# Three full attentions in a decoder kernel: scores of two heads in turn, each contracting over the 64 rows of its half of TensorE's array

### What does this kernel compute?

```python
# cross0: per batch row, 128 queries x 128 keys, 8 heads of 16
scores = jnp.einsum('bthd,bshd->bhts', q, k) / np.sqrt(HEAD_DIM)
scores = jnp.where(src_mask[:, None, None, :] == 0, -jnp.inf, scores)
attn = jax.nn.softmax(scores, axis=-1)
tgt_update = jnp.einsum('bhts,bshd->bthd', attn, v).reshape(b, t, OUT_SIZE)
...
# causal: 16 heads of 8
w = jnp.einsum('bhnd,bhmd->bhnm', q, k) * jax.lax.rsqrt(float(D))
w = jnp.where(mask > 0, w, NEG)
w = jax.nn.softmax(w, axis=-1)
attn = jnp.einsum('bhnm,bhmd->bhnd', w, v)
...
# cross1: 16 heads of 64, one null key and value in front
sim = jnp.einsum('bhid,bhjd->bhij', q, k)
attn = jax.nn.softmax(sim, axis=-1)
out = jnp.einsum('bhij,bhjd->bhid', attn, v)
```

### What was edited?

Heads are scored in pairs. Both heads' matmuls alternate, one contracting over rows 0 to 63 and the other over rows 64 to 127, each into a bank of its own. In `cross0` and `causal` head s of a pass is head `s % 2 * held + s // 2` of the layer, so that the two heads of a pair lie in different halves; `kz` then needs one masked copy per place in a half (4 instead of 8, and 8 instead of 16), and the weights of the values and of the output are reordered on the host. Their score banks become four. `cross1` keeps two banks, and both must be free before a pair is scored.

```diff
+TILE_BANKS = (0, 1, 6, 7)
+def in_tiles(H, dh):
+    held = H // 2
+    return [s % 2 * held + s // 2 for s in range(H)]
+
+    def scores_of_two(h):
+        if before_scores:
+            before_scores(h)
+        if h >= NS:
+            pe.wait_ge(q["scores_used"], h - NS + 2)
+        banks = [ps[:, score_banks[(h + e) % NS], :] for e in range(2)]
+        for e in range(2):
+            pe.matmul(banks[e], mask[0], mask[1], start=True, stop=False)
+        for b in range(QB):
+            tok = slice(b * T, (b + 1) * T)
+            for e in range(2):
+                group, kept = e, h // 2
+                rows = slice(64 * group, 64 * group + 64)
+                ins = pe.matmul(banks[e][:, tok], a["qT"][rows, 0, tok], a["kz"][rows, kept, tok], start=False, stop=(b == QB - 1))
+                if b == QB - 1:
+                    ins.then_inc(q["scores_done"], 1)
...
-    for h in range(NS - 1):
-        scores(h)
+    if tiled:
+        scores_of_two(0)
+    else:
+        for h in range(NS - 1):
+            scores(h)
     for h in range(H):
         if others:
             others(h)
-        if h + NS - 1 < H:
+        if tiled and h % 2 == 0 and h + 2 < H:
+            scores_of_two(h + 2)
+        if not tiled and h + NS - 1 < H:
             scores(h + NS - 1)
         transposed(h)
         if h >= 1:
             weighted(h - 1)
     weighted(H - 1)
...
+def att_tensor_pairs(pe, q, ps, a, H, dh, score_banks, others, before_scores, before_values):
+    def scores(c):
+        before_scores(2 * c)
+        before_scores(2 * c + 1)
+        if c >= 1:
+            pe.wait_ge(q["scores_used"], 2 * c)
+        for b in range(QB):
+            for e in range(2):
+                rows = slice(e * dh, (e + 1) * dh)
+                ins = pe.matmul(ps[:, score_banks[e], b * T:(b + 1) * T], a["qT"][rows, c, b * T:(b + 1) * T],
+                                a["kz"][rows, 2 * c + e, b * T:(b + 1) * T], start=(b == 0), stop=(b == QB - 1))
+                if b == QB - 1:
+                    ins.then_inc(q["scores_done"], 1)
...
+    scores(0)
+    for h in range(H):
+        others(h)
+        if h % 2 and h + 1 < H:
+            scores((h + 1) // 2)
         transposed(h)
         if h >= 1:
             weighted(h - 1)
...
-        a = att_buffers(s, H, dh, G, width)
+        held = 64 // dh if kind != "cross1" else H
+        a = att_buffers(s, H, dh, G, width, held)
...
-                        for h in range(4):
+                        for h in range(2):
                             split(h)
...
-                        if kind != "cross1" and h + 4 < H:
-                            split(h + 4)
+                        if kind != "cross1" and h < held - 2:
+                            split(h + 2)
```

More of the change, by code:

```diff
@@ L748, with att_tensor @@
 ATT_SEMS = "scores_done scores_used probs_ready pt_done pt_used pv_done o_used".split()
-def att_tensor(pe, q, ps, a, H, dh, G, mask, score_banks=(0, 1, 6), others=None, before_scores=None, before_values=None):
-    NS = len(score_banks)
+TILE_BANKS = (0, 1, 6, 7)
+def in_tiles(H, dh):
+    held = H // 2
+    return [s % 2 * held + s // 2 for s in range(H)]
+def att_tensor(pe, q, ps, a, H, dh, G, mask, score_banks=(0, 1, 6), others=None, before_scores=None, before_values=None, tiled=False):
+    NS = len(score_banks)
+    def scores_of_two(h):
[14 more added lines that the diff above has]
+                    ins.then_inc(q["scores_done"], 1)
     def scores(h):
@@ L793, in att_tensor, with transposed, weighted @@
             others(h)
-        if h + NS - 1 < H:
+        if tiled and h % 2 == 0 and h + 2 < H:
+            scores_of_two(h + 2)
+        if not tiled and h + NS - 1 < H:
             scores(h + NS - 1)
+        transposed(h)
+        if h >= 1:
+            weighted(h - 1)
+    weighted(H - 1)
+def att_tensor_pairs(pe, q, ps, a, H, dh, score_banks, others, before_scores, before_values):
[11 more added lines that the diff above has]
+                    ins.then_inc(q["scores_done"], 1)
+    def transposed(h):
+        pe.wait_ge(q["probs_ready"], h + 1)
+        if h >= 2:
+            pe.wait_ge(q["pt_used"], h - 1)
+        for b in range(QB):
+            ins = pe.transpose(ps[:, PT_BANKS[h % 2], b * T:(b + 1) * T], a["prob"][:, h % NPR, b, 0:T], a["ident"][:, :])
+        ins.then_inc(q["pt_done"], 1)
+    def weighted(h):
+        pe.wait_ge(q["pt_used"], h + 1)
+        before_values(h)
+        if h >= 2:
+            pe.wait_ge(q["o_used"], h - 1)
+        bank = ps[:, O_BANKS[h % 2], 0:QB * (dh + 1)].rearrange("p (b d) -> p b d", b=QB)
+        for b in range(QB):
+            ins = pe.matmul(bank[:, b, :], a["pT"][:, h % 2, b * T:(b + 1) * T], a["vo"][:, b, h, :], start=(b == 0), stop=(b == QB - 1))
+        ins.then_inc(q["pv_done"], 1)
+    scores(0)
[3 more added lines that the diff above has]
+            scores((h + 1) // 2)
         transposed(h)
@@ L860, in att_vector, with att_buffers @@
         done += 1
-def att_buffers(s, H, dh, G, width=T):
+def att_buffers(s, H, dh, G, width=T, keys=None):
     return dict(
-        qT=s.sb("qT", [P, H * dh // P, QT]), kz=s.sb("kz", [P, H, QT]), vo=s.sb("vo", [P, QB, H, dh + 1]),
+        qT=s.sb("qT", [P, H * dh // P, QT]), kz=s.sb("kz", [P, keys or H, QT]), vo=s.sb("vo", [P, QB, H, dh + 1]),
         prob=s.sb("prob", [P, NPR, QB, width]), pT=s.sb("pT", [P, 2, QT]), mx=s.sb("mx", [P, 2, QB]),
@@ L1078, in _ @@
                         if now:
-                            att_tensor(pe, q, ps, a, H, dh, G, None, (0, 1), projections, before_scores, before_values)
+                            att_tensor_pairs(pe, q, ps, a, H, dh, (0, 1), projections, before_scores, before_values)
                             projections(H)
@@ L1146, in _ @@
                             mask = (k["identb"][:, :], bc(k["masks"][:, 0:P].unsqueeze(1), [P, QB, P]))
-                        att_tensor(pe, q, ps, a, H, dh, G, mask, before_scores=lambda h: pe.wait_ge(q["kz_ready"], h + 1))
+                        att_tensor(pe, q, ps, a, H, dh, G, mask, TILE_BANKS, before_scores=lambda h: pe.wait_ge(q["kz_ready"], h // 2 + 1), tiled=True)
                         pe.wait_ge(q["o_used"], H // G)
@@ L1262, in others @@
                     def others(h):
-                        if kind != "cross1" and h + 4 < H:
-                            split(h + 4)
+                        if kind != "cross1" and h < held - 2:
+                            split(h + 2)
                         if before:
                             finish_before(h)
-                    att_vector(dve, ch, q, ps, a, H, dh, G, null, (0, 1) if null else (0, 1, 6), others)
+                    att_vector(dve, ch, q, ps, a, H, dh, G, null, (0, 1) if null else TILE_BANKS, others)
             s.barrier()
@@ L2226, in program, with slot_rows, head_columns @@
         quantised_mlp_phase(nc, k, mlp, out)
-def head_rows(H, dh):
-    return (np.arange(P)[:, None] // dh == np.arange(H)[None, :]).astype(np.float32)
+def slot_rows(dh):
+    return (np.arange(P)[:, None] % 64 // dh == np.arange(64 // dh)[None, :]).astype(np.float32)
+def head_columns(H, dh):
+    return np.concatenate([np.arange(h * dh, (h + 1) * dh) for h in in_tiles(H, dh)])
 def chunked(a):
@@ L2276, in layouts @@
     ws, bs = i["L0_xattn_W_src"].T, i["L0_xattn_b_src"]
-    d["c0_w"] = np.concatenate([i["L0_xattn_W_tgt"].T, chunked(ws[:, :C]), chunked(ws[:, C:]), chunked(i["L0_xattn_W_out"].T),
-                                i["L0_xattn_b_tgt"][:, None], bs[:C, None], head_rows(8, 16)], 1)
-    d["c0_rows"] = np.stack([bs[C:], i["L0_xattn_b_out"]])
+    by_tile = head_columns(8, 16)
+    out0 = i["L0_xattn_W_out"].T
+    out0 = np.concatenate([out0[:C], out0[C:][by_tile]], 0)
+    d["c0_w"] = np.concatenate([i["L0_xattn_W_tgt"].T, chunked(ws[:, :C]), chunked(ws[:, C:][:, by_tile]), chunked(out0),
+                                i["L0_xattn_b_tgt"][:, None], bs[:C, None], slot_rows(16)], 1)
+    d["c0_rows"] = np.stack([bs[C:][by_tile], i["L0_xattn_b_out"]])
     wa, ba = i["L1_attn_w_attn"].T, i["L1_attn_b_attn"]
-    d["ca_w"] = np.concatenate([wa, i["L1_attn_w_proj"].T, ba[:C, None], ba[C:2 * C, None], head_rows(16, 8)], 1)
-    d["ca_rows"] = np.stack([ba[2 * C:], i["L1_attn_b_proj"]])
+    by_tile = head_columns(16, 8)
+    d["ca_w"] = np.concatenate([wa[:, :2 * C], wa[:, 2 * C:][:, by_tile], i["L1_attn_w_proj"].T[by_tile], ba[:C, None], ba[C:2 * C, None], slot_rows(8)], 1)
+    d["ca_rows"] = np.stack([ba[2 * C:][by_tile], i["L1_attn_b_proj"]])
     wkv = i["L1_xattn_Wkv"]
```

### What did one profiled run look like?

How to read it: one execution, slowest core, us unless ns; L and a number is a source line. 1 busy time by engine, 2 the same in 40 slices (tenths; PEclk the granted TensorE clock), 3 DMA queues, 4 the chain that set the end, 5 groups by cost and what they waited for, 6 DMA issues and landing times. The chain is left out here.

```text
span 2659.9 us, 32490 instructions
## 1 busy us (share of the span) xinstructions
PE 2036.7 (77%) x10241; PEld 1306.7 (49%) x10254; DVE 1940.1 (73%) x3534; ACT 1384.2 (52%) x2434; POOL 1268.6 (48%) x1171
## 2 busy tenths in 40 slices
PE   4888887888888873876899988698798999553551
PEld 1333333333333323773666666587676676432451
DVE  3899999999999996557988784566554464644658
ACT  4777776777777741223555553243353453234662
POOL 3899999999999993007655550100011111100001
PEclk7999999999999997787999998798799999755995
DMA  3444444444444431001000000100000000000000
GB/s 117 145 143 145 143 159 143 143 160 144 143 146 153 143 111 40 24 1 43 1 1 1 14 1 1 50 1 0 9 9 1 9 8 1 1 0 0 1 0 16
DMA packets 44247, 157.90 MB, mean 59 GB/s; under 512 B 3520, under 2 KB 5312, under 8 KB 43840
## 3 DMA queue, kind: packets, MB, share of 16 engines
q1 hardware_dynamic: 44096, 156.07, 17.4%
HBM read 153.96 MB, written 2.10 MB: 59 GB/s over the span
## 5 line engine op out<-in xcount | busy, mean ns | idle before, releaser
L581 POOL TENSOR_TENSOR m_hc<-m_h,m_rows 128x512 f32<-128x512 f32 x512 | 650.9, 1293 | 37.9 <-DVE m_h L524 26.0
L635 PE MATMUL m_ps<-m_hc,ident 128*128 128x512 f32 x1024 | 542.0, 638 | 85.2 <-POOL m_hc L581 68.4
L524 DVE TENSOR_TENSOR_SCAN m_h<-m_dA,m_ps 128x512 f32<-128x512 f32 x336 | 398.0, 1201 | 38.8 <-PE m_ps L651 34.7
L635 PEld LDWEIGHTS m_ps<-m_hc,ident 128*128 128x128 f32 x1024 | 182.5, 200 | 338.4 <-POOL m_hc L581 215.1
L601 ACT ACTIVATE m_dA<-m_dt,m_A 128x508 f32<-128x508 f32 x336 | 236.0, 714 | 72.9 <-DVE m_h L524 71.0
L571 POOL TENSOR_TENSOR m_dBu<-m_dtu,m_rows 128x512 f32<-128x512 f32 x176 | 230.9, 1312 | 2.8 <-POOLq L79 2.8
L524 DVE TENSOR_TENSOR_SCAN m_h<-m_ps,m_dBu 128x512 f32<-128x512 f32 x176 | 213.4, 1212 | 0.5 <-POOL m_dBu L571 0.4
L1902 PE MATMUL q_ps<-q_junk,q_bits 128*128 128x256 bf16 x800 | 120.2, 310 | 118.9 <-DVE q_junk L1937 118.9
L512 DVE TENSOR_TENSOR m_ps<-m_ps,m_rows 128x512 f32<-128x512 f32 x256 | 178.4, 697 | 16.4 <-PEq L79 3.9
L1177 POOL TENSOR_TENSOR cross_nullpart<-cross_prob,cross_nv 128x260 f32<-128x260 f32 x64 | 40.3, 629 | 307.5 <-DVE cross_osb L835 176.9
L844 DVE TENSOR_REDUCE cross_mx<-cross_ps 128x4 f32<-128x512 f32 x96 | 65.9, 687 | 127.6 <-PE cross_ps L764 127.4
(11 more groups left out here) (344 smaller groups left out, 4759.7 us busy)
## 6 DMA issues: line engine op xcount, KB each, us to landing
m_rows<-m_rows_dram SPq DMA_DIRECT2D x128, 1024.0 KB, 5.3
cross_ctq<-in_ctx SPq DMA_DIRECT2D x8, 512.0 KB, 4.2
w_W<-in_c_w SPq DMA_DIRECT2D x1, 3072.0 KB, 9.6
m_taps<-in_mamba_taps SPq DMA_DIRECT2D x4, 512.0 KB, 7.7
m_Wp<-in_mamba_w SPq DMA_DIRECT2D x4, 443.0 KB, 6.5
f_Wq<-in_f_w SPq DMA_DIRECT2D x2, 768.0 KB, 8.0
f_Wr<-in_f_w SPq DMA_DIRECT2D x2, 580.0 KB, 6.0
X<-in_x SPq DMA_DIRECT2D x1, 1024.0 KB, 4.7
```

Source lines behind the costliest of these rows:

```text
L524: dve.tensor_tensor_scan(h[:, g % H_SLOTS, :], decay_of(g), term_of(g), 0.0, ALU.mult, ALU.add).then_inc(q["scan_done"], 1)
L581: pool.tensor_tensor(hc[:, g % 6, :], h[:, g % H_SLOTS, :], row_of(g, 1), ALU.mult).then_inc(q["hc_done"], 1)
L635: pe.matmul(ps[:, g % MC, :], ident[:, :], hc[:, g % 6, :], start=(i < MC), stop=(i >= NK - MC)).then_inc(q["acc_done"], 1)
```

### How long did it take before?

| | before |
|---|---|
| median of 3 runs | 2665.76 us (2665.0 to 2667.36) |
| the profiled execution's own time | 2661.7 us |
| its span | 2659.9 us |
| PE busy, whole span | 2036.7 us (77%) |
| DVE busy, whole span | 1940.1 us (73%) |
| 1048 to 1170 us, most of `cross0` (122 us): PE, DVE, ACT busy; granted clock | 102.71, 73.63, 33.64 us; 0.85 |
| 1700 to 1893 us, `causal` (193 us): PE, DVE, ACT busy; granted clock | 174.80, 129.57, 82.06 us; 0.93 |
| 1990 to 2190 us, the middle of `cross1` (200 us): PE, DVE, ACT busy; granted clock | 185.04, 106.72, 87.03 us; 0.96 |

### What was predicted before the run?

TensorE was taken to set the pace in all three stages. The saving was 75 + 7 - 9 - 3 - 4 = 66 us, taken as 62 us, giving 2604 us, within 2586 to 2634 us.

### Did it help?

Change in run time: +0.54%.

The changed kernel takes 2682.2 us in the median, the kernel before, run beside it, 2668.1 us: a ratio of 1.0054 with a 95% interval of 1.0040 to 1.0068: 0.5% slower, a small loss but a clear one. One of the six executions of the changed kernel took 4350.8 us and is left out of the ratio. The forecast was 2604 us. The profiled execution took 2680.9 us, with a span of 2679.1 us.

The account below looks back on a forecast made before the run.

Parts of the forecast that it names:

- the first heads of a quad wait some 4 us in all: In 12 quads, the first head waits 0.4 us for its partner's scores, some 4 us given back in all.
- TensorE sets the pace in all three stages: TensorE busy 174.8 of 193 us in `causal`, 185 of 200 us mid-`cross1`, about 84% of `cross0`; VectorE half to two thirds.
- the halves overlap, 0.47 us a head, 75 us in all: In all three stages, scoring two heads in turn takes about 0.47 us per head from TensorE, 75 us over 160 heads.
- the waits of the two banks cost `cross1` some 12 us: In `cross1`, two score banks give back 9 us in the quads' last heads and 3 us in the others.
- 0.47 us was not to be had in its last heads: In a `cross1` quad's last three or four heads, VectorE sets the pace, 2.61 us a head, so 0.47 us is not collected.
- two fewer masked copies save 7 us: Ahead of the value sum, two fewer key copies save 2 x 0.48 us in each of 8 quads, 7 us.
- the clock was a minor risk: TensorE's clock may be granted otherwise; with VectorE and ScalarE nearer the path, this lowered the saving from 66 to 62 us.
- The rival in the prediction: Halves do not overlap behind full-array matmuls, 2.1 us a pair, about 1 us open in `cross1`: 2690 us; slower overall 0.04.

### Why was the prediction wrong?

The prediction was 62 us saved, to 2604 us, most of it 75 us from scores of two heads that overlap on the two halves of the array. The kernel became 14 us slower instead.

**The main cause.** TensorE's clock was granted at 1.2 instead of 2.4 GHz for some 33 us more of `cross0` (105 us, before 72) and 38 us more of `causal` (92, before 54). Two things the change brought did it: scores over half of the array, and waits of up to 2.2 us for probabilities where scores had lain before. The clock's part is shown from both sides. With only the contraction halved, order and copies as before, the kernel took 2891.9 us (1.0845 of the kernel before) at clocks of 0.57 and 0.56 in the two stages. With extra matmuls of no use in the waits at a quad's start the changed kernel went from 1.0054 to 1.0003 of the time before, and with six more in `cross0` to 0.9944, though the transposes behind the filled waits came no sooner (2.47 us from the start of the matmuls ahead of the wait to the seventh head's transposes in `cross0`, with the extra matmuls and without). With two heads scored in turn as in the change, but over all 128 rows, the clock was 0.78 in `cross0` and 0.82 in `causal`, between the kernel before (0.79, 0.88) and the changed one (0.72, 0.80): in `causal` the order has most of the loss of clock, in `cross0` the halves.

**That the first heads of a quad wait some 4 us in all.** The prediction allowed 0.4 us in each of 12 quads, for the partner's scores. TensorE's waits for probabilities grew from 3.6 to 15.9 us in `cross0` and from 3.4 to 9.9 us in `causal`, some 19 us in eight quads. The first head waits 0.54 us, about as forecast; the second waits 1.06 to 2.23 us, because no scores lie between its transposes and those of the first, and in `cross0` the seventh waits 1.51 us. With all 128 rows in the same order these waits were 13.6 and 7.6 us, so the order makes them, not the cheaper scores.

**That TensorE sets the pace in all three stages.** Right for `causal` and for most of `cross1`. In `cross0` it waits for VectorE and ScalarE at the first heads and at the seventh of every quad once scores come in pairs (2.23 and 1.51 us in the quad looked at, before 0.21 and 0.44), and behind each of those two waits a slow stretch follows.

**That the halves overlap, 0.47 us a head, 75 us in all.** The mechanism held: 16 records of a pair take 1.16 us, as in the local attention. The size did not. The prediction divided sums of busy time, 1.05 us for a head before; such a sum counts a tail of 0.16 us under which the next instruction already runs. From start to the next instruction's start a head's scores cost 0.89 us before and 0.55 us after, a saving of 0.34 us, or 54 us over 160 heads. The two mask matmuls and the transposes behind the halves then take a little longer (0.53 us for two masks, before 0.22 each; transposes 0.49, before 0.44). A whole head of `causal` at the full clock costs 2.35 us before (1712.38 to 1714.73 us) and 2.10 us after (a pair from 1748.34 to 1752.54 us): 0.25 us saved, not 0.47. The head before:

```profile
1712.38 0.38 PE L762 MATMUL causal_ps<-masks,identb 128*128 128x512 bf16 x1
1712.59 1.05 PE L764 MATMUL causal_ps<-causal_kz,causal_qT 128*128 128x128 f32 x8
1713.48 0.60 PE L773 MATMUL causal_ps<-ident,causal_prob 128*128 128x128 f32 x4
...
1714.73 0.38 PE L762 MATMUL causal_ps<-masks,identb 128*128 128x512 bf16 x1
```

In `cross1` it is less still.

Timeline of two heads of `cross1` before:

```profile
2064.79 1.06 PE L764 MATMUL cross_ps<-cross_kz,cross_qT 128*128 128x128 f32 x8
...
2066.96 1.08 PE L1050 MATMUL cross_ps<-cross_xT,w_W 128*128 128x512 f32 x2
2067.87 1.05 PE L764 MATMUL cross_ps<-cross_kz,cross_qT 128*128 128x128 f32 x8
...
2072.25 0.94 PE L764 MATMUL cross_ps<-cross_kz,cross_qT 128*128 128x128 f32 x7
```

and after, with VectorE and ScalarE between:

```profile
2083.27 1.16 PE L848 MATMUL cross_ps<-cross_kz,cross_qT 64*128 64x128 f32 x16
...
2084.47 0.69 DVE L924 TENSOR_REDUCE cross_mx<-cross_ps 128x4 f32<-128x512 f32 x1 [3.74 <-PE cross_ps L848]
...
2085.47 0.69 DVE L934 TENSOR_TENSOR cross_prob<-cross_ps,cross_mx 128x512 f32<-128x512 f32 x1
2085.70 1.08 PE L1131 MATMUL cross_ps<-cross_xT,w_W 128*128 128x512 f32 x2
...
2086.19 0.63 ACT L892 ACTIVATE cross_prob<-cross_prob 128x516 f32<-128x516 f32 x1 [2.17 <-DVE cross_prob L934]
...
2086.88 0.66 PE L858 MATMUL cross_ps<-ident,cross_prob 128*128 128x128 f32 x4
...
2090.60 0.60 PE L848 MATMUL cross_ps<-cross_kz,cross_qT 64*128 64x128 f32 x6
```

From the start of one score group to the next but one before (2064.79 to 2072.25 us), and from one pair to the next after (2083.27 to 2090.60 us), two heads last 7.46 us and 7.33 us. Of the 0.68 us that the pair saves, 0.27 us goes in front of the second head's transposes (1.18 us after the start of the projection ahead of them, where before the next instruction followed that projection in 0.91 us). They now wait for the chain that starts with the pair's end: maximum, subtraction and exponential, done at 2086.82 us.

**That the waits of the two banks cost `cross1` some 12 us, and that 0.47 us was not to be had in its last heads.** The kind was right and the amount too small. By the prediction's own terms some 17 us were left of 30 us of cheaper scores in `cross1`; with the pairs in `cross1` alone the kernel stood at 0.9997 (0.9987 to 1.0006), a gain of at most 3.5 us.

**That two fewer masked copies save 7 us.** They save next to nothing in a quad of `causal`: in the second quad the first mask matmul starts 9.77 us after the copy of the quad's input before (1745.35 and 1755.12 us) and 9.74 us after it in the changed kernel (1768.18 and 1777.92 us). The copies were not what the quad waited for there: before, VectorE already stood idle for 0.94 us ahead of the value sum, until TensorE's own projection ended. In `cross0` the value sum starts 2.45 us after that projection's start before (1156.53 and 1158.98 us) and 1.99 us after (1124.60 and 1126.59 us), about 0.5 us sooner in the quads looked at. Together that is some 2 us in eight quads.

**That the clock was a minor risk.** This is the step that failed. The prediction had the clock in half a sentence: 66 us became 62 for it and for VectorE and ScalarE together. It cost as much as the change could bring. An estimate from the windows: taking half of the low-clock time off each stage leaves 197 us before and 184 us after for `causal`, and 135 and 135 us for `cross0`. So at the full clock the change would save 13 us in `causal` and next to none in `cross0`, where the longer waits use up what the cheaper heads bring, and the clock takes back 19 and 16 us. The rival in the prediction, halves that do not overlap at 2.1 us a pair, did not occur: a pair's scores took 1.10 us from start to the next start.

The Trainium skill, "TensorE: Matmul & The Clock Gate", section "What's actually happening", says that the clock is gated by how busy TensorE was shortly before. The traces agree in direction, waits of 1.5 and 2.2 us in the changed kernel being followed by slow stretches. Few gaps alone did not bring the clock back: in the kernel with only the contraction halved TensorE was busy for 66.1 of 69 us at a clock of 0.50.

### What carries over to other kernels?

Where TensorE's clock is below 1 in a stage's windows, work taken from it is not saved until the clock has been looked at: ask what the remaining matmuls still do, and which waits the removed or moved work had been filling. Price a matmul from its start to the next instruction's start, at a known clock, and not by its busy sum. If a shorter stage comes out slower with longer matmuls, put spare matmuls into the waits, as many as leave the next real instruction where it was. If the time falls, it was the clock. Here two such steps turned +0.54% into -0.56%. Try the same in the kernel before as well; that was not done here, so what the pair scoring itself is worth with the clock mended stays open.

### What was not expected of the hardware?

Scores over 64 rows, one head at a time, lowered the granted clock of `causal` from 0.88 to 0.56, with no wait for probabilities over 0.36 us; in one quad it did not come back for 69 us and more. Whether the rows or the slower succession of such matmuls does it was not separated. Half-array matmuls of one head alone were also slower at the full clock than those over all rows (8 records in 1.09 us against 0.89 us from start to the next start), while two heads in turn on the two halves took 1.10 us for 16 records. And the slow stretch behind a wait ranged from none (after 2.18 us with the pair order over the whole array, and after 1.13 us in the kernel before) to 20 us (the changed kernel's first quad of `causal`, after 0.54 and 1.06 us), so single quads vary by several microseconds.
